# Low parts of query and key: from VectorE to GpSimd, behind its scatters, for batches 3 to 7

## What was changed

GpSimd gets the subtraction that makes the low part, with the same wait for the high part. It is issued in the third group (query) and the fourth group (key) of batches 1 to 5, for batches 3 to 7, behind that period's scatters and ahead of its gathers. VectorE keeps the splits of batches 0 to 2.

```diff
@@ gpsimd
+            def split_low(b, k):
+
+                pool.wait_ge(high_ready, b.at(2 * b.n + k + 1, 2))
+                nc.gpsimd.tensor_tensor(low[k], qk[:, k], high[k].bitcast(F32), ALU.subtract).then_inc(split, 1)
+
...
                             scatter(n)
                     if i < 2 and b.n + 2 < NB:
                         rope_qk(b.plus(2), i)
+                    if i >= 2 and 0 < b.n and b.n + 2 < NB:
+                        split_low(b.plus(2), i - 2)
                     if b.n >= EXPERTS_AT:
@@ vector
-            def split_low(b, k):
-
-                dve.wait_ge(high_ready, b.at(2 * b.n + k + 1, 2))
-                nc.vector.tensor_tensor(low[k], qk[:, k], high[k].bitcast(F32), ALU.subtract).then_inc(split, 1)
...
-                        if pair == 2 and i in (2, 3) and b.n + 2 < NB:
-                            (split_low if b.n > 0 else split_qk)(b.plus(2), i - 2)
+                        if pair == 2 and i in (2, 3) and b.n == 0:
+                            split_qk(b.plus(2), i - 2)
```

## The program it belongs to

```python
xn = _layernorm(x)
# attention, of xn
qkv = xn @ qkv_w.T + qkv_b            # split into q, k, v of 16 heads of 8
q, k = apply_rope(q, cos, sin), apply_rope(k, cos, sin)
scores = einsum('bhqd,bhkd->bhqk', q, k) / sqrt(8)
attn = softmax(where(causal, min, scores)) @ v
attn = attn @ out_w.T + out_b
# experts, of xn
gate = softmax(xn @ gate_w); top 2, shares normalised
h = gelu(xn @ w1[e] + b1[e]);  y = h @ w2[e] + b2[e]
out = x + attn + sum of share * y over the two experts
```

## Baseline

| what | value |
|---|---|
| time, median of 3 runs | 570.95 us (568.96 to 571.38) |
| the profiled execution: its time, its span | 572.01 us, 570.2 us |
| busy: PE, DVE, ACT, POOL | 494.1, 404.2, 337.6, 224.9 us (87, 71, 59, 39%) |
| chain that ended last, by engine | PE 63%, DVE 25%, issue 6%, ACT 5% |
| low part on DVE (line 884) x10 | 680 / 683 / 3096 ns, least / median / most |
| high part on ACT (line 736) x10 | 630 / 632 / 632 ns, first at 137.5 us, last at 473.8 us |
| rotary product on POOL (line 587) x14 | 1274 ns each |
| scatter on POOL (line 644) x64 | 970 ns each, from 129.4 to 221.3 us |
| POOL busy, 150 to 165, 165 to 180, 180 to 195 us | 11.43, 12.16, 12.45 of 15 us |
| POOL busy, 400 to 420, 420 to 440 us | 15.27, 7.63 of 20 us |

### Its profile

How to read it: one execution, slowest core, us unless ns; L and a number is a source line. 1 busy time by engine, 2 the same in 40 slices (tenths; PEclk the granted TensorE clock), 3 DMA queues, 4 the chain that set the end, 5 groups by cost and what they waited for, 6 DMA issues and landing times.

```text
span 570.2 us, 13722 instructions
## 1 busy us (share of the span) xinstructions
PE 494.1 (87%) x4602; PEld 324.9 (57%) x4602; DVE 404.2 (71%) x831; ACT 337.6 (59%) x844; POOL 224.9 (39%) x238
## 2 busy tenths in 40 slices
PE   7796987787798888879999999999978988878886
PEld 5464443334444444469999999996444444444433
DVE  8978568796866767746666666665778878878833
ACT  1403465475566666656666666667766765665673
POOL 7567820268778878100000000000671583333350
PEclk9989599998999999979999999999999999999999
DMA  8310227442362263432222222220312423411121
GB/s 230 80 32 5 58 58 226 124 124 67 102 174 82 66 171 102 172 87 69 67 65 68 64 67 67 65 65 27 88 45 82 108 55 95 111 51 45 31 61 43
DMA packets 57459, 48.42 MB, mean 85 GB/s; under 512 B 8000, under 2 KB 47040, under 8 KB 57280
## 3 DMA queue, kind: packets, MB, share of 16 engines
q1 hardware_dynamic: 52064, 37.79, 23.7%
q0 software_dynamic: 4096, 8.40, 5.0%
q10 hardware_dynamic: 1248, 1.57, 1.0%
HBM read 17.38 MB, written 16.19 MB: 59 GB/s over the span
## 4 chain that ended last, share of the span: by engine, by line
PE 63%; DVE 25%; issue 6%; ACT 5%; DVEq 1%; ACTq 0%
PE st L1491 11%; PE po L1312 11%; PE st L1256 11%; PE st L1277 7%; PE st L1500 5%; DVE nm L919 5%; PE wk L1500 5%; DVE nm L908 4%; ACT probs L767 4%; PE wk L1294 4%; DVE nm L913 3%; PE st L1332 2%; DVE nm L915 2%; DVE xn_room L866 1%; PE wk L1268 1%
## 5 line engine op out<-in xcount | busy, mean ns | idle before, releaser
L767 ACT ACTIVATE probs<-st 128x384 f32<-128x384 f32 (+1 forms) x384 | 181.1, 523 | 133.6 <-PE st L1277 130.6
L1256 PE MATMUL st<-stack 32*128 32x512 f32 (+3 forms) x512 | 93.3, 398 | 55.1 <-DVEq L917 22.2
L919 DVE TENSOR_REDUCE nm<-wk 128x2 f32<-128x1024 f32 (+2 forms) x130 | 123.4, 953 | 23.2 <-PE wk L1294 22.1
L1256 PEld LDWEIGHTS st<-stack 32*128 32x128 f32 x512 | 44.8, 185 | 142.9 <-ACT probs L767 89.9
L814 ACT ACTIVATE scratch<-st,scratch 128x128 f32<-128x128 f32 x284 | 80.9, 367 | 50.2 <-PE st L1491 50.2
L587 POOL TENSOR_TENSOR scratch<-scratch,rope_sb 128x512 f32<-128x512 f32 x14 | 17.8, 1274 | 198.4 <-ACT scratch L685 192.1
L1268 PE MATMUL wk<-stack 32*128 32x512 f32 (+3 forms) x512 | 90.1, 388 | 2.0 <-DVE nm L919 1.9
L1312 PE MATMUL po<-probs,v_sb 128*9 128x512 f32 (+3 forms) x1024 | 88.5, 441 | 0.0
L651 POOL DMA_INDIRECT late<-y_dram,place x64 | 61.0, 953 | 65.1 <-DVE acc L1179 51.8
L1491 PE MATMUL st<-scratch 128*128 128x128 f32 x568 | 80.0, 285 | 4.1 <-ACT scratch L807 2.9
L1491 PEld LDWEIGHTS st<-scratch 128*128 128x128 f32 x568 | 70.4, 195 | 8.1 <-issue 3.5
(11 more groups left out here) (143 smaller groups left out, 675.8 us busy)
## 6 DMA issues: line engine op xcount, KB each, us to landing
stack<-halves SPq DMA_DIRECT2D x93, 128.0 KB
xg_dram<-late SPq DMA_DIRECT2D x12, 384.0 KB, 4.1
late<-xg_dram SPq DMA_DIRECT2D x71, 64.0 KB, 1.8
y_dram<-scratch SPq DMA_DIRECT2D x71, 64.0 KB, 1.6
xn_room<-in_w_dram SPq DMA_DIRECT2D x1, 2064.0 KB, 7.5
acc<-in_x_dram SPq DMA_DIRECT2D x8, 256.0 KB, 4.9
w_sb<-in_w_dram SPq DMA_DIRECT2D x8, 256.0 KB
out_dram<-acc SPq DMA_DIRECT2D x7, 256.0 KB
```

The costliest lines, as they stand in the source:

```text
L767: nc.scalar.activation(probs[i % 2][:, 2 * gp + h, at:at + w], st[:, n % ST_BANKS, 0:w], ACT.Exp, scale=SCALE).then_inc(st_free, 1)
L919: nc.vector.tensor_reduce(dst, src, AX.X, ALU.max, negate=True).then_inc(wk_free[w], 1)
L1256: last = nc.tensor.matmul(st[:, (n + h) % ST_BANKS, col:col + width], k[r, i_k, kt * P:kt * P + P], q[r, i_k, kt * P:S], start=piece == 0, ...
```

## Timing with the edit

The kernel now needs 3.8% more time.

The changed kernel takes 592.14 us (median of 4 runs, 590.41 to 594.84) against 571.16 us for the kernel before (median of 4, 568.96 to 571.97). The ratio is 1.038, with a 95% interval of 1.033 to 1.043: it is slower by about 21 us.

A forecast was written before the change was run, and what follows sets the result against it. TensorE and VectorE were taken to set the pace in turn, with a queue off that chain becoming the limit. The sum was 571 + 14 (period 9) + 4 (period 13) - 3 (relief) = 586 us, range 578 to 592.

The forecast's parts named there:

- The main cause: Batches 1 and 2: low parts behind GpSimd's scatters come late, SyncE's in-order queue holds row maxima; slower by over 0.5%, chance 0.91.
- The first standstill: Head of period 9: key's low part at 171.7 us, maxima there at 182, everything stops for about 14 us.
- The second standstill: Period 13: GpSimd through at 219.8 us, start at about 230 where the delayed chain wants 226, another 4 us.
- The step that failed: Closing sum over the whole kernel: 571 + 14 + 4 - 3 = 586 us.
- The relief of VectorE: From batch 3 on, with no scatters ahead on GpSimd, the change gives back about 3 us.
- The price on GpSimd: Each moved subtraction costs about 1.27 us on GpSimd, like its rotary products, against 0.68 us median on VectorE.

## Review

### Why the prediction was wrong in size

The direction was right, and 586 us with an upper bound of 592 was forecast; 592.14 was measured, just past the bound. Periods are numbered 4 x batch + group. The pieces are SyncE's copies of high and low parts into the stacks; the row maxima, which SyncE also carries, are what TensorE needs at the head of each period. Term by term:

**The main cause.** The forecast said that low parts made behind GpSimd's scatters come so late that SyncE's in-order queue holds the row maxima of period 9 behind the pieces, until TensorE stops, and the same again at period 13. That is what sets the outcome: TensorE stood idle for 18.75 us and 5.04 us at the heads of these two periods, where it had been idle for 0.82 and 0.83 us. Leaving the low parts on VectorE and only delaying the pieces until GpSimd had issued those scatters gave 591.5 us, as slow as the change (592.1) and 21 us above the kernel before. Issuing the late pieces one period later, behind the maxima of period 9, gave 579.4 us, and putting the subtraction ahead of its period's scatters 577.1 us.

**The first standstill: 14 us forecast, right.** The maxima were expected to be there at 182; TensorE went on at 181.26, 13.2 us later than before. The mechanism held, but that the time came so close was in part luck, since errors cancelled in it. GpSimd was through 2.2 us earlier than reckoned (169.5, not 171.7), mostly because this execution was 1.9 us ahead where GpSimd began the scatters of period 6 (142.00, not 143.86). And the two steps of the maxima took 179.80 - 175.50 = 4.3 us, not the 2.6 of the kernel before: behind eight piece transfers and a weight load the store alone took 3.1 us to complete where it had taken 1.4. Their landing, estimated at 1.8 us, took 1.4 (179.80 to 181.17).

**The second standstill: 4 us forecast, right.** Period 13 starts at 232.09, before at 212.63, so 19.5 us late, when the delay had settled at 15.6 us behind the first standstill: 3.9 us more.

**The step that failed: the sum stops when the wait stops.** The forecast had no term for what follows a standstill, and that term is 2.4 + 2.6 = 5.0 us: TensorE was 13.2 us late at the head of period 9 and the periods settled at 15.6 us; then 19.5 us late at the head of period 13, and they settled at 22.1. With it, 571.2 + 13.2 + 3.9 + 5.0 - 1.2 = 592.1 us; the 1.2 is the relief below. The reason is in the granted clock, the share of TensorE's full speed that it was given. Windows of the changed kernel across the restart (length, then busy us of PE, PEld, DVE, ACT and POOL, then granted clock, DMA share, GB/s):

```profile
181.20:183.20 2.00, 1.94 (x12) 0.79 (x16) 0.49 (x1) 0.82 (x2) 1.70 (x2) 0.50 0.82 193
183.20:185.20 2.00, 2.00 (x15) 0.51 (x8) 0.73 (x1) 0.26 (x1) 1.39 (x3) 0.50 0.74 202
185.20:187.20 2.00, 2.00 (x9) 0.78 (x7) 1.29 (x3) 0.87 (x2) 1.49 (x2) 0.60 0.79 224
187.20:189.20 2.00, 2.00 (x25) 0.91 (x24) 1.16 (x3) 1.45 (x3) 0.96 (x1) 1.00 0.51 175
```

After the 18.75 us of idleness the clock is 0.50 of full, which is 1.2 GHz, for over 4 us, and 2.4 GHz from 187.2 on. The same instructions at the head of the period, in TensorE's timeline of the changed kernel and then of the kernel before:

```profile
182.53 1.90 PE L1314 MATMUL po<-probs,v_sb 128*9 128x512 f32 x8
...
185.59 1.67 PE L1334 MATMUL st<-xnT,w_sb 128*128 128x512 f32 x2
187.19 0.33 PE L1258 MATMUL st<-stack 32*128 32x128 f32 x2
```

```profile
168.85 1.05 PE L1312 MATMUL po<-probs,v_sb 128*9 128x512 f32 x8
...
170.55 1.08 PE L1332 MATMUL st<-xnT,w_sb 128*128 128x512 f32 x2
171.56 0.33 PE L1256 MATMUL st<-stack 32*128 32x128 f32 x2
```

The weighing of the values takes 1.90 us, not 1.05, and the projection 1.67 us, not 1.08. The scores behind the projection are reached 187.19 - 181.26 = 5.93 us into the period instead of 171.56 - 168.08 = 3.48: the whole 2.4 us are lost by there, with TensorE busy throughout. Traffic isn't the difference, as the share of busy DMA engines was as high in the kernel before (0.77 and 0.81 from 168 to 172). The second restart shows the same: 0.50 from 232.0 to 238.0, and these scores are reached after 6.12 us, not 3.48, which is the whole 2.6. The Trainium skill, "TensorE: Matmul & The Clock Gate", section "What's actually happening", has the half clock as the array's default and says that activity releases it. By that rule TensorE comes out of a long standstill at the half clock, and the trace agrees, with 0.50 after both. The price doesn't follow the length of the standstill. At the head of period 9, 18.75, 13.37 and 4.40 us of idleness (the change; VectorE's low parts with only the pieces delayed; the subtraction ahead of the scatters) lengthened the period by 2.4, 1.6 and 1.5 us. At the head of period 13, 5.04, 3.39 and 3.81 us lengthened it by 2.6, 2.8 and 2.7.

**The relief of VectorE: 3 us forecast, 1.2 us measured.** The 3 us were not worked out: half of the six subtractions of 0.68 us in batches 3 to 5 would have been 2.0. The relief is one shortened period of four, 0.6 us in batch 4 and 0.6 us in batch 5 (in batch 3 this stretch holds the experts, and nothing can be told from it); the third group's period stays 11.8 us long with the subtraction or without it, so there VectorE had room. In batches 1 and 2 the relief is swallowed. Without VectorE's first subtraction the interval up to period 8's maxima was 11.81 us, where the kernel before had 13.15 and two other kernels that kept this subtraction on VectorE had 12.34 and 12.38. But what ends the standstill is GpSimd, and TensorE only waits longer. With GpSimd used for batches 5 to 7 alone the kernel took 568.4 us, faster than the 570.9 us of the kernel before.

**The price on GpSimd: right.** The subtraction took 1.28 us there and 0.68 us on VectorE, 1.9 times. The Trainium skill, "Trainium Architecture — The Big Picture", section "The five engines, in one table", names streaming elementwise work as twice as slow on GpSimd; the trace agrees. It wasn't this price but the place in the queue that cost.

Sum from the traces: 13.2 + 2.4 + 3.9 + 2.6 = 22.1 us, less 1.2 us of relief, less 1.2 us over the experts and plus 0.9 us at the end that I don't attribute: 20.6 us, the difference of the two spans.

### What to carry to other kernels

An engine with a low busy share (GpSimd 39%) can still be a whole period behind its program: look at when it reaches the place where the new work goes, not at how much room it has on average. Here its last scatter of period 7 ended at 168.8 us in the kernel before, when TensorE had begun period 9. Follow the product through every in-order queue behind it, since there it delays things that don't need it. When a sum contains a standstill of TensorE, add what the low clock costs after it, here 1.5 to 2.8 us for each standstill of 3.4 to 18.8 us.

### What the runs showed of the hardware

- After all seven standstills of 3.39 us and more in these runs, the granted clock was 0.50 at the restart and the first scores took 0.79 or 0.80 us, where running on gave 0.50. After the shortest, 2.60 us at the head of period 14 (the pieces one period later), the first scores still took 0.50 us at a clock of 1.00 (231.6 to 232.6), and the clock then was 0.50 from 233.6 to 236.0; this period was 0.9 us longer than in the kernel before. Half clock isn't confined to such places: the kernel before has 0.50 from 132 to 134 us, with 0.80 us of idleness at the head of its period.
- The 16 KB store of the row maxima completed after 1.4 us in the quiet places of the kernel before, and after 2.8 to 3.1 us in eight of eight cases directly behind eight piece transfers and a weight load. That this traffic is the cause isn't shown: in the kernel before one store took 3.1 us too (216.92 to 220.00), 2.0 us behind the last transfer of the queue.
- VectorE's subtraction took 3.10 us when it ran beside GpSimd's three rotary products (139.5 to 143.7 us), of which 3.01 us were on the chain, and 0.68 us at the median. Two other kernels that kept it on VectorE show the same coincidence, with 2.29 and 2.33 us. It wasn't tested by itself.
